# Routed experts in one pass: gate/up and down of each gathered tile together, results added by row scatters into x1 in HBM

## The edit

Gate, up and down of a tile are now done in one loop, down two steps behind the gather; down has the PSUM pair that was the third of a rotation, and gate/up the other two. All gate/up weights and, but for the last expert's, all down weights have a place of their own in SBUF. They are cast to bf16 in HBM ahead: the down weights and the shared down weights in steps 21 to 26 of attention. Down's result is scaled as before, but each half of 512 columns is a tile of its own and is added to x1 in HBM by an indirect DMA with an add; rows of a tile that hold no token go to 128 rows of padding behind x1. One row can be a target of two tiles, so a half's scatter waits for the one before it. The third stage then only loads x1, which holds the routed sum, adds shared down and normalises.

```diff
+GPOS = [147264, 89920, 106304, 122688, 180032, 1216, 17600, 57152]
+DPOS = [163648, 171840, 139072, 196416, 204608, 81728, 73536, 163648]
-    x1_dram = nc.dram_tensor("x1dram", [TOK, E], F32, kind="Internal").ap()
+    x1_dram = nc.dram_tensor("x1dram", [TOK + PAD, E], F32, kind="Internal").ap()
...
+            attention_left(sp)
             sp.wait_ge(m_pre, 16 * 14)
-            sp.wait_ge(p_P, NP)
-            load_copy(1)
-            attention_left(sp)
-            for e in (2, 3, 4):
-                load_copy(e)
+            load_gate_up(1)
+            sp.wait_ge(m_pred, 16 * NEXP)
+            for e in (0, 1):
+                load_down(e)
+            load_gate_up(2)
+            load_down(2)
+            load_gate_up(3)
             for k in range(NFILL, 32):
                 store_hidden(k)
...
             sp.wait_ge(p_shu, 32)
-            for e in (6, 7):
-                load_copy(e)
+            sp.wait_ge(v_tab, 2)
+            load_down(3)
+            load_gate_up(4)
+            load_down(4)
+            load_gate_up(5)
+            load_down(5)
+            load_gate_up(6)
+            load_down(6)
+            load_gate_up(7)
...
+            sp.wait_ge(p_gu, 16)
+            sp.dma_start(out=SD[:], in_=sdb_dram).then_inc(m_sd, 16)
+
+            sp.wait_ge(p_dn, 16)
+            load_down(7)
+
+            sp.wait_ge(p_gu, 34)
+            sp.dma_start(out=hs[:], in_=hs_dram).then_inc(m_hl, 16)
...
-            for t in range(ET):
...
-                sp.wait_ge(a_y, t + 1)
-                sp.wait_ge(v_y, t + 1)
-                sp.dma_start(out=bass.AP(y_dram.tensor, 128 * t * E,
-                                         [[E, 128], [1, E]]),
-                             in_=yb[t % 3][:]).then_inc(m_y[t % 3], 16)
             sp.wait_ge(p_dn, ET)
-            for m in range(3, 6):
+            for z in range(2):
+                sp.wait_ge(m_ya[z], 16 * ET)
+            for m in range(6):
                 load_x1(m)
...
             for t in range(ET + 2):
                 if t < ET:
                     rows_turn(t)
                 if 1 <= t <= ET:
-                    gate_up(t - 1)
+                    off = gate(t - 1)
                 if t >= 2:
                     hidden_turn(t - 2)
+                if 1 <= t <= ET:
+                    up(t - 1, off)
+                if t >= 2:
+                    down(t - 2)
...
-            for t in range(ET):
-                down(t)
             for m in range(NTT):
                 shared_down(m)
...
+            def down_out(t):
+                v.wait_ge(p_dn, t + 1)
                 if t >= 2:
+                    v.wait_ge(m_ya[1], 16 * (t - 1))
+                v.tensor_scalar(yh[2 * (t % 2) + 1][:], dpair[1][:],
+                                probs[:, t:t + 1], None,
+                                ALU.mult).then_inc(v_y, 1)
...
+                if 21 <= s < 25:
+                    precast_down(2 * s - 42)
+                    precast_down(2 * s - 41)
+                if s >= 25:
+                    precast_shared(s - 25)
...
+            def add_rows(t):
+
+                for z in range(2):
+                    if z == 0:
+                        q.wait_ge(a_y, t + 1)
+                    else:
+                        q.wait_ge(v_y, t + 1)
+                    if t:
+                        q.wait_ge(m_ya[z], 16 * t)
+                    q.indirect_dma_start(
+                        out=half_rows,
+                        out_offset=bass.IndirectOffsetOnAxis(
+                            ap=toks[z][:, t:t + 1], axis=0),
+                        in_=yh[2 * (t % 2) + z][:], in_offset=None,
+                        compute_op=ALU.add).then_inc(m_ya[z], 16)
...
             for t in range(ET):
-                gather_rows(t)
...
+                if t + 3 < ET:
+                    gather_rows(t + 3)
+                if t >= 2:
+                    add_rows(t - 2)
+            add_rows(ET - 2)
+            add_rows(ET - 1)
             q.wait_ge(p_dn, ET)
-            q.wait_ge(v_route, 1)
             gchain(q.memset(mhalf, -0.5))
-            gather_y(0)
-            gather_y(1)
             for m in range(NTT):
-                if m + 2 < NTT:
-                    gather_y(m + 2)
...
+                rstd2(m)
```

More of the change, by code:

```diff
@@ L183, in pad_to_end, with pad_to @@
                 sb(name, [128, n], F32, stack)
+        def pad_to(at, stack):
+            assert at >= used[0] and (at - used[0]) % 32 == 0, (at, used[0])
+            if at > used[0]:
+                sb(f"gap{used[0]}_{at}", [128, (at - used[0]) // 4], F32, stack)
         def sem(name):
@@ L268, in build_program @@
         assert used[0] - used0 <= 14592
[L269 to L276, removed]
+        assert used[0] <= 52448
+        pad_to(68160, sf)
+        tcp = sb("tcp", [128, 6 * ET], F32, sf)
         wts = sb("wts", [128, 32], F32, sf)
@@ L279, in build_program @@
         wb = sb("wb", [128, 96], BF16, sf)
-        hb = [sb(f"hb{j}", [128, 512], BF16, sf) for j in range(2)]
         base8 = sb("base8", [128, 8], F32, sf)
-        pad_to_end("padf", 139264, sf)
-        wall = sb("wall", [128, 69632], BF16, sf)
+        assert used[0] <= BASE + 16384
+        pad_to(73536, sf)
+        Vh = sb("Vh", [128, 6 * 32 * ET], BF16, sf)
+        assert used[0] <= 89920
         sf.close()
@@ L306, in build_program @@
         sh.close()
-        used[0] = used0
-        so = contextlib.ExitStack()
-        pad_to_end("pado", 139264 - 32768, so)
+        low.close()
+        used[0] = 256
+        se = contextlib.ExitStack()
+        toki = sb("toki", [128, ET], U32, se)
+        toks = [sb(f"toks{z}", [128, ET], U32, se) for z in range(2)]
+        probs = sb("probs", [128, ET], F32, se)
+        etab = sb("etab", [1, 2 * ET], I32, se)
+        assert used[0] <= LOW
+        pad_to(LOW + 32768, se)
+        yh = [sb(f"yh{j}", [128, 512], F32, se) for j in range(4)]
+        sg = sb("sg", [128, 512], F32, se)
+        hTt = sb("hTt", [128, 512], BF16, se)
+        hb = sb("hb", [128, 512], BF16, se)
+        pad_to(46912, se)
+        xgT1 = sb("xgT1", [128, 1024], BF16, se)
+        xgT = [sb("xgT0", [128, 1024], BF16, se), xgT1]
+        xg = [sb(f"xg{j}", [128, 1024], BF16, se) for j in range(3)]
+        assert used[0] <= BASE
+        se.close()
+        used[0] = 256
+        sw_ = contextlib.ExitStack()
+        pad_to(LOW, sw_)
+        wall = sb("wall", [128, (SB_END - LOW) // 2], BF16, sw_)
+        sw_.close()
+        used[0] = 256
+        so = contextlib.ExitStack()
+        pad_to(HSPOS, so)
+        hs = sb("hs", [128, 8 * TOK], BF16, so)
+        pad_to(XPOS, so)
+        xs = [sb(f"xs{j}", [128, 1024], F32, so) for j in range(6)]
+        pad_to(SDPOS, so)
         SD = sb("SD", [128, 8192], BF16, so)
[L312 to L315, removed]
+        pad_to(SQPOS, so)
+        sqx = sb("sqx", [128, 1024], F32, so)
+        pad_to(STPOS, so)
+        ust2 = sb("ust2", [128, 8 * NTT], F32, so)
         so.close()
@@ L377, in build_program @@
             sem("v_var2"))
+        v_tab = sem("v_table")
         g_rs2 = sem("g_rstd2")
@@ L472, in prog_sync @@
                 sp.dma_start(out=aw_dram[j], in_=wide[0][:]).then_inc(m_zero, 16)
+            sp.dma_start(out=bass.AP(x1_dram.tensor, TOK * E, [[E, PAD], [1, E]]),
+                         in_=wide[0][:].bitcast(F32)).then_inc(m_zero, 16)
             sp.dma_start(out=rc[:], in_=rc_h).then_inc(m_rc, 16)
@@ L613, in load_x1 @@
+            sp.wait_ge(p_gu, 34)
+            sp.dma_start(out=hs[:], in_=hs_dram).then_inc(m_hl, 16)
             def load_x1(m):
-                sp.dma_start(out=xrow(m),
+                sp.dma_start(out=xs[m % 6][:],
                              in_=bass.AP(x1_dram.tensor, 128 * m * E,
@@ L1008, in at_offset, with gate @@
                 return ins
-            def gate_up(t):
-                g, u = pairs[t % 2]
+            def gate(t):
                 if t < NEXP:
@@ L1016, in gate_up, with up @@
                     pe.wait_ge(a_P, NP)
-                    pe.wait_ge(v_route, 2)
+                    pe.wait_ge(v_route, 1)
                 elif t == 1:
-                    pe.wait_ge(v_route, 3)
+                    pe.wait_ge(v_tab, 2)
                 else:
                     pe.wait_ge(v_h, t - 1)
[L1022 to L1028, removed]
+                off = load_offset(f"gate{t}", etab[0:1, t:t + 1], 0,
+                                  max(GPOS) - LOW)
+                for c in range(8):
+                    ins = at_offset(off, c, pairs[t % 2][0][:],
+                                    xgT[t % 2][:, 128 * c:128 * c + 128],
+                                    c == 0, c == 7)
+                ins.then_inc(p_gate, 1)
+                return off
+            def up(t, off):
+                for c in range(8):
+                    ins = at_offset(off, 8 + c, pairs[t % 2][1][:],
+                                    xgT[t % 2][:, 128 * c:128 * c + 128],
```

(158 more changed lines are left out.)

205 lines of the change are left out of this document (77 added, 128 removed).

## The computation

```python
# attention over a window of 17 keys, then layernorm(x + attention) -> x1
logits = xf @ Wr + expert_bias                  # xf: x1 as rows, D = 1024, 8 experts
top_v, top_i = jax.lax.top_k(logits, 2)
probs = jax.nn.softmax(top_v, axis=-1)
rw = jnp.zeros_like(logits).at[jnp.arange(T)[:, None], top_i].set(probs)
gate = jnp.einsum('td,edf->tef', xf, Wg)        # F = 512
up = jnp.einsum('td,edf->tef', xf, Wu)
h = jax.nn.silu(gate) * up
eo = jnp.einsum('tef,efd->ted', h, Wd)
out = jnp.einsum('te,ted->td', rw, eo)
out = out + jax.nn.silu(xf @ Sg) * (xf @ Su) @ Sd   # shared expert, width 1024
x = _layernorm(x1 + out)
```

## The kernel as it stood

| | us |
|---|---|
| time, median of 3 runs (lowest, highest) | 1096.49 (1095.29, 1098.58) |
| span of the profiled execution, slowest core (core 4) | 1088.5 |
| spans of the 8 cores | 1063.5 to 1088.5 |
| TensorE matmul busy, whole span | 841.2 (77%) |
| VectorE, ScalarE, GpSimd busy | 484.1, 366.3, 259.9 |
| DMA moved | 196.44 MB, mean 180 GB/s |

### One profiled run, no edit

One profiled execution on the slowest core, in us unless ns is written; L12 is line 12 of the kernel. 1 busy time (PEld: TensorE's weight loads), 2 busy tenths in 40 slices (PEclk: granted clock), 3 DMA queues, 4 the chain that ended last, 5 costly groups with the idle time before them and its releaser, 6 DMA issues.

```text
span 1088.5 us, 19230 instructions; the slowest of 8 cores (1063.5 to 1088.5 us)
## 1 busy us (share of the span) xinstructions
PE 841.2 (77%) x5783; PEld 449.1 (41%) x5783; DVE 484.1 (44%) x968; ACT 366.3 (34%) x602; POOL 259.9 (24%) x403
## 2 busy tenths in 40 slices
PE   1975887887888687855889998698999975897660
PEld 0543544544554454533444443344555432343220
DVE  1213554565666566553553536222223221336664
ACT  0243334455554434443421231012222221322433
POOL 3011222223222323242200001222222000006773
PEclk9988898899999888877998999899999988998985
DMA  8997666873986678739507138878873978878995
GB/s 163 164 163 143 134 130 138 182 157 114 179 188 150 136 167 203 165 115 175 164 30 175 60 120 276 271 151 121 138 136 105 269 187 313 314 285 268 321 328 218
DMA packets 64755, 196.44 MB, mean 180 GB/s; under 512 B 13556, under 2 KB 27508, under 8 KB 59956
## 3 DMA queue, kind: packets, MB, share of 16 engines
q0 software_dynamic: 18592, 71.31, 37.1%
q1 hardware_dynamic: 46068, 123.91, 35.0%
HBM read 174.14 MB, written 87.38 MB: 240 GB/s over the span
## 4 chain that ended last, share of the span: by engine, by line
PE 47%; DMA 19%; DVE 13%; issue 9%; ACT 6%; POOL 3%; DVEq 1%; SPq 1%; ACTq 0%; POOLq 0%
PE ps L1006 14%; PE ps L682 6%; PE ps L671 5%; DMA ydram<-yb 5%; PE ps L694 5%; DMA xg<-xbdram,toki 4%; PE ps L874 4%; PE ps L866 4%; DVE bden L1244 3%; DMA scdram<-sw 2%; ACT sw L1668 2%; DMA WK<-Wk 2%; DMA XT<-ydram,slots 2%; PE ps L987 2%; DMA yb<-ydram,slots 1%
## 5 line engine op out<-in xcount | busy, mean ns | idle before, releaser
L1006 PE MATMUL ps<-wall,xgT 128*128 x624 | 146.8, 390 | 0.7 <-issue 0.6
L1006 PEld LDWEIGHTS ps<-wall,xgT 128*128 128x128 bf16 x624 | 61.1, 100 | 69.9 <-issue 8.6
L671 PE MATMUL ps<-XT,WQ 128*128 128x448 bf16 (+1 forms) x320 | 71.6, 376 | 17.0 <-DMA WK<-Wk 17.0
L1092 PE MATMUL ps<-SD,hs 128*128 128x512 bf16 x256 | 64.6, 414 | 22.9 <-DVE xs L1565 12.8
L1668 ACT COPY sw<-ps 112x512 f32<-112x512 f32 (+1 forms) x76 | 77.1, 1121 | 12.1 <-PE ps L768 9.1
L1537 DVE TENSOR_TENSOR hb<-sil,ps 128x512 bf16<-128x512 f32 x39 | 26.8, 688 | 120.5 <-ACT sil L1792 120.5
L1006 PE MATMUL ps<-wall,XT 128*128 x264 | 63.6, 401 | 21.5 <-DVE yb L1550 18.5
L866 PE MATMUL ps<-XT,SG 128*128 128x512 bf16 x256 | 68.4, 415 | 14.0 <-DMA SU<-Su 9.1
L682 PE MATMUL ps<-WV,XT 128*128 128x512 bf16 x304 | 78.2, 405 | 0.0
L671 PE MATMUL ps<-XT,WK 128*128 128x464 bf16 (+1 forms) x320 | 73.7, 380 | 0.0
L1792 ACT ACTIVATE sil<-ps 128x512 f32<-128x512 f32 x39 | 23.3, 597 | 146.1 <-PE ps L1006 146.1
(11 more groups left out here) (247 smaller groups left out, 1527.5 us busy)
## 6 DMA issues: line engine op xcount, KB each, us to landing
ydram<-yb SPq DMA_DIRECT2D x39, 512.0 KB, 3.6
scdram<-sw SPq DMA_DIRECT2D x36, 448.0 KB, 6.4
wall<-wgbdram SPq DMA_DIRECT2D x7, 2048.0 KB
xr<-x SPq DMA_DIRECT2D x16, 512.0 KB, 6.4
x1dram<-xr SPq DMA_DIRECT2D x16, 512.0 KB, 5.1
wide<-awdram SPq DMA_DIRECT2D x18, 448.0 KB, 4.9
wgbdram<-Wg POOLq DMA_DIRECT2D x7, 1024.0 KB, 13.0
wgbdram<-Wu POOLq DMA_DIRECT2D x7, 1024.0 KB, 12.9
```

What stands on the lines that cost most here:

```text
L671: ins = pe.matmul(pP[use % 2][:, 0:w], W[:, 1024 * c + 128 * k:1024 * c + 128 * k + 128], xt(k, col, w), start=k == 0, stop=k == 7)
L1006: ins = pe.matmul(out, lhsT, w.bitcast(BF16), start=first, stop=last)
L1092: ins = pe.matmul(b[z][:], hs[:, TOK * c + 128 * m: TOK * c + 128 * m + 128], SD[:, 1024 * c + 512 * z: 1024 * c + 512 * z + 512], start=c ...
```

## Forecast, written ahead of the run

Scatters' chain at 6.3 us a tile, just above TensorE's 5.75, was to decide: 697 + 224 + 10 + 60 + 10 = 1001 us, 22 more for the chain gives 1023, some 12 more gives 1035; range 1000 to 1110.

## On the chip

The kernel now needs 1.4% more time.

The changed kernel takes 1112.1 us (median of 4 runs, 1105.23 to 1114.04) against 1097.18 us before (median of 4). The ratio is 1.0144, with a 95% interval of 1.0106 to 1.0181: slower by 1.4%, clear of the noise though small. In some executions, whatever the kernel, the cores of one die or of both run slower; such executions are left out of the times given here. Its profiled execution has a span of 1112.5 us on the slowest core, 5, and 1095.5 to 1112.5 us over the eight.

The account below looks back on a forecast made before the run.

Parts of the forecast that it names:

- Start of the pass at 697 us: End of attention: the change was taken to act only from about 697 us on, the first term of the sum.
- some 12 us: Last term: casts moved into the end of attention, plus the 8 us by which measured time exceeds the span.
- TensorE's 5.75 us a tile: Merged pass: 4.03 us for 28 matmuls plus 1.72 for eight more, 224 us for 39 tiles.
- the chain of scatters at 6.3: Merged pass: each half waits until its last scatter has landed; a turn of 6.3 us, adding 22 us.
- a turn of 8 us: Strongest way to a slower kernel: the scatter's turn makes the pass 312 us, time about 1102; slower had 0.20.
- An adding scatter as a gather and little more: Merged pass: gathers take 0.95 us to issue and 5.0 median to land; an adding scatter also reads its target.
- Ten us for the weight loads behind the shared pass: Early in the merged pass: eight weight loads behind the shared pass may cost 10 us.
- The shared weights and rows, loaded inside the pass, at no cost: Merged pass: the sum held no term for loading shared down weights and shared hidden rows.
- Third stage, 60 us and 10 of tail: Shared down stage: 1 MB a tile, 16 MB at 307 GB/s or 55 us, given 60, with 10 of tail.

## Review

### Why the prediction was wrong

The main cause of the slower kernel is the place of the casts. Ten casts of weights to bf16 (eight of down weights, two for shared down, 20 MB of f32 read) went to the last steps of attention: seven from the long gate/up pass, the rest from transfers that had cast while loading. There the eight of down weights fill the DMA engines (share 0.99 from 600 to 650 us on the slowest core where it was 0.21), the small stores of the shared expert's hidden rows land after 45.5 instead of 2.4 us, VectorE waits for their buffers and TensorE for VectorE, and TensorE does 14.60 us of work in 50 where it had done 48.52. The first gather of the routed pass comes 45.4 us later. Two runs show that this is the cause and not a companion; each is compared by its ratio to the kernel before on the same chip. With those casts alone left out the kernel was 3.4% or 37 us faster than with them (1070.93 us) and 1.9% faster than the kernel before, and 44.1 of the 45.4 us came back; and the kernel before, with its seven casts alone moved there, was 2.4% or 27 us slower than without the move (1122.3 us).

The Trainium skill, "DMA: Bandwidth & Descriptors", section "Queues, rings and completion order", says that each DMA engine takes turns between the queues it has work for, a whole packet at a time. By that rule a store is not let past the casts: its packets take turns with theirs. The trace agrees so far that from 600 to 650 us the 262 packets of the queue with the casts took 83.3% of the engines' time, 2.5 us each, and the 1,407 of the queue with the stores 15.5%, 0.09 us each, so that a turn of the casts is some thirty times one of the stores. No run here shows the order of the packets.

The forecast was 1035 us and the time 1112.1, 77 more. By the medians of the cores 43 of them lie ahead of the first gate/up product (740.0 us, forecast 697), 29 between it and the first shared down product (284.9, forecast 256) and 6 behind that (76.2, forecast 70). Point by point, in the order of the sum:

- **Start of the pass at 697 us, with casts priced inside "some 12 us"** that also held the 8 us between span and measured time. This is the step that failed. It left about 4 us for the casts; their removal measured 37 us of time and 44 us of start. DMA time that looked free in this stretch (a share of 0.21 over 50 us, 0.40 over the 70 us ahead) is about 80 us of whole engines. What a cast costs could be read ahead: in the gate/up pass of the kernel before, with one issued every 13.3 us, the share was 0.80 from 800 to 820 us, and after the last one it was 0.25. By this a cast takes some 7.3 us of all engines and eight take 58: they would just fit over the whole 120 us, but not in the 55 us in which they were issued, and nothing was left for what had to land among them. Measured on the slowest cores, the queue with the casts took 78.4% of the engines' time over the 120 us against 10.8% before, 81 us more, which is all that was free.
- **TensorE's 5.75 us a tile, the chain of scatters at 6.3, which was to decide.** Near in size: 6.1 us a tile where no large load is in flight. But there TensorE sets the pace, with 6.0 us of work a tile, and the chain decides only where its scatters are held up. The way to a slower kernel that was named, a turn of 8 us, did not happen as a steady turn: the pass took 7.3 us a tile in the mean because of stalls.
- **An adding scatter as a gather and little more.** Its landing was taken as near the gathers' 5.0 us and measured 5.2 at the median, but by luck: a plain scatter lands after 2.8 us in the same stretch, and the add nearly doubles that. With plain scatters the kernel was 1.6% or 18 us faster. The add kept the engines at a share of 0.82 for 130 GB/s, against 0.34 for 119 GB/s without it on the same core, and each issue took 1.56 us of GpSimd against 0.97. It shows less in the steady tile, which TensorE sets, than in how long the other loads and the recovery from a stall take. This 18 us overlaps with the next two items and is not added to them.
- **Ten us for the weight loads behind the shared pass.** Too small. Without those 13 MB the pass was 20 us shorter (265.2 us from the first gate/up product on) and the kernel 1.8% or 20 us faster. A scatter issued while they are in flight holds its half of y for up to 15.7 us, and the two buffers of each half let TensorE run only two tiles ahead.
- **The shared weights and rows, loaded inside the pass, at no cost.** Missed: without them the pass to its last down product was 11.5 us shorter, though TensorE then waited 25.4 us for them at its end. These 11.5 and the 10 by which the weights went beyond their ten are 21 of the 29 us by which the pass exceeded its forecast; the rest was not taken apart.
- **Third stage, 60 us and 10 of tail.** Right in kind: it fell from 117.9 to 76.2 us, because the gathers of y are gone and TensorE (58.59 us busy in 76) takes the place of DMA as its limit. The 6 us beyond the forecast are of the size of a wait of 7.3 us of TensorE behind VectorE, which itself waited 16.3 us for the first x1 tile; that is loaded only when the last scatters have landed.

So the removal of y's stores and gathers did what was forecast, and moving the casts that made room for it cost more. Even without the casts the kernel was only 1.9% faster than before and not the forecast 5.6%, mostly for the pass (278.9 us from the first gate/up product on, forecast 256). What stays open: the casts in yet another place, such as early attention, or spaced further apart, and a pass with more than two buffers for y were not tried.

### What to carry to other kernels

A stretch with a low DMA share is only as free as its share times its length: price what is moved there by the engine time it took where it stood, and then ask which small transfers with few buffers must still come through while it runs. Here eight casts of 1 MB written were handed over within 55 us, with nothing to hold them back, and stores that had landed after 2.4 us took 45.5. A chain in which each transfer waits for the one before should be judged by its landing with the heaviest neighbours of its stage, not by its quiet landing, and its buffers by how long that lasts.

### What the hardware showed

- The add in an indirect DMA (256 KB, 128 rows) lengthened its landing from 2.7 to 2.8 us to 5.1 to 5.2 us (medians of cores 4 to 7, 900 to 980 us), raised the share of the DMA engines from 0.34 to 0.82 at about the same GB/s (core 1), and its issue on GpSimd from 0.97 to 1.56 us.
- The seven casts took nothing measurable from a pass that TensorE filled (both passes took 273.6 us with them and 274.1 without), and 32.5 us from a stretch with stores that had to land. In the changed kernel the granted TensorE clock fell there too, to a mean of 0.69 from 600 to 650 us against 1.00 before (core 5 against core 4), while the engine was idle for most of the stretch; after stalls of 8.2 and 10.3 us in the pass the next eight matmuls took 3.57 us against 1.89 at full clock, so part of each loss is work at the lower of the two levels, 1.2 GHz.
